# Attention scores issued by units of two heads in groups of two, three, two and one, value products two key tiles at a time

### What is the reference?

```python
attn = jnp.einsum('bqhd,bkhd->bhqk', q, k) / jnp.sqrt(jnp.asarray(hd, x.dtype))
attn = jax.nn.softmax(attn, axis=-1)
attn_out = jnp.einsum('bhqk,bkhd->bqhd', attn, v).reshape(B, S, D)
...
expert_out = jnp.einsum('bsd,edf->bsef', x, W_experts) + b_experts
moe_out = jnp.einsum('bsef,bse->bsf', expert_out, combine)
return attn_out + moe_out
```

### Which lines change?

The scores of a period are no longer issued by key tiles (two, two, two and two units) but by units: two, three, two and one. The one at the end joins the two at the head of the next period. The two key tiles of the second pair of products stand together, ahead of the last unit.

```diff
-                def scores(key):
-
-                    g, it, kt = key // (QS * KT), key // KT % QS, key % KT
-                    if key == KT - NT:
-                        pe.wait_ge(late, 12 * 16)
-                    if g and it == 0 and kt == 0:
-                        pe.wait_ge(arrived[g % 2], LOADED * ((g + 1) // 2))
-                    for pair in range(PAIRS):
-                        u = 2 * key + pair
+                def scores(units):
+
+                    for u in units:
+                        key, pair = u // PAIRS, u % PAIRS
+                        g, it, kt = key // (QS * KT), key // KT % QS, key % KT
+                        if key == KT - NT and pair == 0:
+                            pe.wait_ge(late, 12 * 16)
+                        if g and it == 0 and kt == 0 and pair == 0:
+                            pe.wait_ge(arrived[g % 2], LOADED * ((g + 1) // 2))
                         if u >= BANKS:
                             pe.wait_ge(exp_done, u - BANKS + 1)
...
                 for key in range(0, KEYS, 4):
-                    scores(key)
+                    u = PAIRS * key
+                    scores(range(u, u + 2))
                     if key % KT == 4 and key >= KT:
                         turn_back(key // KT - 1)
                     if key:
                         products(key - 2)
                         products(key - 1)
-                    scores(key + 1)
+                    scores(range(u + 2, u + 5))
                     if key:
                         experts(key // 4 - 1)
-                    scores(key + 2)
+                    scores(range(u + 5, u + 7))
                     products(key)
-                    scores(key + 3)
                     products(key + 1)
+                    scores(range(u + 7, u + 8))
```

### What does the profiler show before the change?

How to read it: one execution, slowest core, us unless ns; L and a number is a source line. 1 busy time by engine, 2 the same in 40 slices (tenths; PEclk the granted TensorE clock), 3 DMA queues, 4 the chain that set the end, 5 groups by cost and what they waited for, 6 DMA issues and landing times. The chain is left out here.

```text
span 2939.4 us, 50156 instructions
## 1 busy us (share of the span) xinstructions
PE 2716.1 (92%) x17696; PEld 1275.8 (43%) x17696; DVE 1164.9 (40%) x2469; ACT 2340.7 (80%) x3176; POOL 320.1 (11%) x564
## 2 busy tenths in 40 slices
PE   5888878679999999799999997999999979999999
PEld 2677767533333334333333344333333343333333
DVE  7777779642222224422222235222222352222222
ACT  2577773269999996599999975999999759999998
POOL 0377763200000001000000010000000000000000
PEclk9999999889999999899999998999999989999999
DMA  3000004670404002704040027140400172404000
GB/s 119 4 0 0 0 20 152 210 140 1 56 9 62 1 15 100 172 1 55 1 70 1 15 71 182 20 56 1 70 1 8 54 194 32 55 1 55 1 8 22
DMA packets 78297, 149.55 MB, mean 51 GB/s; under 512 B 9816, under 2 KB 39768, under 8 KB 73368
## 3 DMA queue, kind: packets, MB, share of 16 engines
q1 hardware_dynamic: 78104, 146.96, 22.5%
HBM read 95.35 MB, written 51.45 MB: 50 GB/s over the span
## 5 line engine op out<-in xcount | busy, mean ns | idle before, releaser
L1113 ACT ACTIVATE att_probs<-att_s_ps 128x1024 f32<-128x1024 f32 x2048 | 1932.3, 1036 | 222.4 <-PE att_s_ps L1051 222.3
L1062 PE MATMUL att_pv_ps<-att_probs,values 128*17 128x512 f32 x8192 | 1033.9, 599 | 0.0
L1051 PE MATMUL att_s_ps<-qst,kst 50*128 50x512 f32 x4096 | 760.5, 448 | 2.0 <-ACT att_probs L1113 1.1
L1051 PEld LDWEIGHTS att_s_ps<-qst,kst 50*128 50x128 f32 x4096 | 321.8, 186 | 754.1 <-ACT att_probs L1113 647.3
L1148 DVE TENSOR_TENSOR att_biased<-att_x_ps,att_bpair 128x512 f32<-128x512 f32 x256 | 177.1, 692 | 1120.5 <-PE att_x_ps L1083 1120.5
L1083 PE MATMUL att_x_ps<-att_wp,xt 128*128 128x512 f32 x1536 | 428.1, 414 | 0.0
L1062 PEld LDWEIGHTS att_pv_ps<-att_probs,values 128*17 128x17 f32 x8192 | 162.0, 96 | 420.5 <-issue 349.6
L1083 PEld LDWEIGHTS att_x_ps<-att_wp,xt 128*128 128x128 f32 x1536 | 269.2, 188 | 142.4 <-issue 95.6
L325 PE MATMUL sweep_pred<-state,wr 128*128 128x128 f32 x2048 | 271.0, 288 | 46.0 <-DVE state L310 27.3
L325 PEld LDWEIGHTS sweep_pred<-state,wr 128*128 128x128 f32 x2048 | 247.1, 198 | 70.5 <-DVE state L310 50.1
L357 POOL TENSOR_TENSOR sweep_free<-sweep_kept,drive 128x128 f32<-128x128 f32 x512 | 243.6, 505 | 181.0 <-ACT sweep_kept L333 181.0
(11 more groups left out here) (139 smaller groups left out, 1130.6 us busy)
## 6 DMA issues: line engine op xcount, KB each, us to landing
pieces<-pr_piece SPq DMA_DIRECT2D x64, 512.0 KB, 3.3
qst<-pieces SPq DMA_DIRECT2D x72, 256.0 KB
kst<-pieces SPq DMA_DIRECT2D x72, 256.0 KB
xy<-in_x SPq DMA_DIRECT2D x16, 512.0 KB, 7.8
proj_x<-in_x SPq DMA_DIRECT2D x16, 512.0 KB, 4.1
x<-proj_x SPq DMA_DIRECT2D x16, 512.0 KB, 2.9
acc<-x SPq DMA_DIRECT2D x16, 512.0 KB, 5.5
att_wpair<-in_wexp SPq DMA_DIRECT2D x16, 512.0 KB, 24.8
```

Source lines behind the costliest of these rows:

```text
L1051: ins = nc.tensor.matmul(s_ps[:, u % BANKS, h, :], kst[rows, g % 2, pair, kt * P:(kt + 1) * P], qst[rows, g % 2, pair, it * SPAN:(it + 1) ...
L1062: ins = nc.tensor.matmul(pv_ps[32 * h:32 * h + VC, :], values[:, kt, g * GH + h, :], probs[:, (2 * key + h // 2) % SLOTS_OF_PROBS, h % 2, ...
L1113: nc.scalar.activation(probs[:, u % SLOTS_OF_PROBS, :, :], s_ps[:, u % BANKS, :, :], ACT.Exp, scale=HD ** -0.5).then_inc(exp_done, 1)
```

### What were the times without the change?

| what | value |
|---|---|
| median of 3 runs | 2944.49 us (2943.68 to 2945.98) |
| profiled execution: its own time, span | 2940.65 us, 2939.4 us |
| TensorE matmuls busy | 2716.1 us, 92% of the span |
| ScalarE busy | 2340.7 us, 80% |
| VectorE busy | 1164.9 us, 40% |
| exponentials (L1113) | 2048 of 1036 ns, 1932.3 us busy, 222.4 us idle before them, 222.3 of that until scores came |
| value products (L1062), scores (L1051), experts (L1083) on TensorE | 1033.9, 760.5, 428.1 us busy |
| four transposes of one `turn_back` (L1071), in the timeline | 0.66 us |
| mean granted clock of TensorE | 0.969 of full speed |

### What was expected?

TensorE's order bounds the kernel before; after, a loop through ScalarE bounds plain periods and TensorE's work turn-back periods. Gains of 12 us (plain) and 18 us (turn-back), together about 30 us, gave 2915 us, range 2885 to 2943.

### What happened to the run time?

The edit saved 1.2% of the run time.

| what | before | after |
|---|---|---|
| median of 4 runs each | 2945.23 us (2943.68 to 2946.66) | 2910.57 us (2907.0 to 2911.95) |
| ratio after / before | | 0.9881, 95% interval 0.9863 to 0.9898 |
| profiled span | 2939.4 us | 2909.9 us |
| attention of the last batch, from its first matmul to the end | 534.7 us | 526.5 us |
| period of four key tiles, plain (no turn back), in all batches | 8.04 to 8.08 us, mean 8.06 | 7.97 to 8.00 us, mean 7.98 |

What follows compares the result with a forecast made beforehand.

Steps and rivals of the forecast that it cites:

- the two switches: TensorE's steady period of four key tiles: two of eight switches between kinds of work go, worth 0.32 us.
- the new list: TensorE's own work in a plain period after the change: 2 x 0.90 + 2.28 + 2 x 1.84 = 7.76 us.
- comes back as a wait in plain periods: Third unit ahead of the experts waits for an exponential: 0.26 of the 0.32 us comes back in each plain period.
- The prediction's loop: Through TensorE and ScalarE, last unit via exponentials to third unit, experts and products: 8.02 us per plain period.
- a list without any wait: Fast side: were there no wait for exponentials, 0.32 x 256 gained would give about 2863 us.
- the transposes fill the wait: The 60 turn-back periods: transposes (0.6 us) fill the wait; TensorE's 8.36 us sets the period against 8.68 before.
- the prediction's sum: Gain in turn-back periods, taken as 0.3 x 60 = 18 us; together with plain periods about 30 us.
- the term for the plain periods: About 196 plain periods: 0.06 us left in each after the new wait, 12 us in all.
- The strongest way to the other side: Third unit ahead of the experts costs 0.67 us after its stall; loop 8.25, about 2960 us; slower overall had chance 0.11.

### Why was the prediction right?

The main cause of the gain is that TensorE switches between kinds of work (scores, products, experts) six times in a period of four key tiles instead of eight, which makes its own list 0.33 us shorter: 8.06 us before, 7.73 after. In the plain periods, three of four, 0.24 us of that comes back as a wait for an exponential, and 7.98 us were measured. In the others, with the four transposes of a turn back, nothing comes back: 8.64 us before, 8.32 after. Before the change TensorE's list had no gap and set the period. With the regrouped scores but the two products still apart, so with eight switches, the kernel took 2949.64 us against 2944.38, and its plain period was 8.06 us. With an eighth of the exponentials left out, the kernel before took 2948.37 us: ScalarE was not the limit.

What the two switches cost was sized right. The prediction made the new list 7.76 us; the changed kernel with an eighth of the exponentials left out runs its plain periods in 7.72 to 7.76 us, mean 7.73. Groups of one, two and three units measured 0.42, 0.66 and 0.90 us, so a unit is 0.24 (the prediction estimated 0.23 and showed no row for it) and a group's start and end about 0.18; products of one and two key tiles take 0.98 and 1.84, so 0.86 each and 0.12 for a group. One group of each less is 0.30 us of the 0.33; the other 0.03 isn't accounted for. The Trainium skill, page "TensorEngine Tiling (Array Packing)", section "Tiling Modes", says that a change of the tiling mode drains TensorE. Scores here work on two halves of the rows and products on four groups of columns, and the trace agrees that a change costs something (0.30 us for two), without telling drain from weight load.

That most of it comes back as a wait in plain periods was right too. The third unit ahead of the experts needs a score buffer that an exponential has to empty: the third in a row, the first being that of the last unit of the period before. The prediction's loop (last unit to its exponential 0.55, three exponentials to the third unit 2.91, that unit 0.44, experts and two units 2.28, two products 1.84) made 8.02 us; the trace has 0.54 + 2.91 + 0.43 + 2.25 + 1.84 = 7.97. Taking an eighth off the exponentials of the changed kernel removed the wait and 47 us, to 2863.42 us, where a list without any wait had been put at about 2863 us. The Trainium skill, page "Perfetto Trace Analysis", section "Identifying Performance Opportunities", says that the same gap repeating on the engine that should be full can mean too few buffers for the next tile. The trace agrees, with 0.24 us lost ahead of the third unit in every plain period and three score buffers, though no run here had a fourth.

In periods with a turn back the transposes fill the wait, as predicted: the third unit goes straight through, and the period is 8.32 us against 8.64 before, where 8.36 against 8.68 was expected.

The sizes: a plain period gained 0.08 us instead of 0.06. A turn period gained the 0.32 that was expected, which the prediction's sum rounded to 0.3. By the means, 0.08 x 196 + 0.32 x 60 is 35 us; in the profiles the four attentions became 33.7 us shorter, and by the medians the kernel gained 34.7 us where 30 was forecast. That the term for the plain periods came so near is in part luck. It is a small difference of two sums of 8 us, made from single pairs of starts: 8.08 was 0.02 over the mean period before, 8.02 was 0.04 over the mean after, both on the same side, and each 0.01 us is 2 us of the kernel.

The strongest way to the other side did not come about: it needed the third unit to cost as much as a group of two, 0.67 us, and it cost 0.43. The loop can win, however: with the products joined but the scores left in pairs, so that four units stand in a row, the period was 8.66 us and the kernel took 3095.11 us.

### What carries over to other kernels?

When an engine without gaps alternates between kinds of work, count the switches and price one from groups of different lengths; then, before merging groups, follow each buffer round the loop to the other engine and back, because the longer of list and loop set the period in every run here. A merge that makes a group as long as there are buffers, plus one, can cost more than the switches it saves (here 5.2%), and moving one unit elsewhere turns the same merge into a gain of 1.2%. To see which of the two binds, make the other engine's instructions a little shorter, in a kernel that serves for this test alone, since it leaves out part of the result. Here no change (8.06 and 8.07 us) meant the list, and a gain down to the list's length (7.98 to 7.73 us) meant the loop.

### What did the runs show of the hardware?

The hand-over from ScalarE to TensorE repeated closely: from the start of one exponential to the score released by the third one it was 2.91 us both at the start of a batch in the kernel before and in the steady period of the changed one, and from a group's first score after products to its exponential 0.54 or 0.55 us in both kernels. A single unit issued right after such a wait cost no more than one issued between products (0.43 and 0.42 us), so the wait itself left no further cost on TensorE. The granted clock stayed at its upper level with these waits: 1.00 over the stretch from 2000 to 2040 us, in the changed kernel and in the one with four units in a row, whose matmuls were busy for 37.12 of those 40 us.
